# Queries ahead of values, and each batch's routing one batch later, in a causal-attention and mixture-of-experts kernel

**Trace summary.** The page is one execution under the profiler, slowest core; times in us unless marked ns, Lnnn a source line. Parts: engine busy times, 40 slices in busy tenths (PEclk is TensorE's granted clock), DMA queues, the critical chain, the costliest instruction groups (busy, mean ns, idle before and its releaser), DMA issues.

```text
span 253.8 us, 4910 instructions
## 1 busy us (share of the span) xinstructions
PE 200.2 (79%) x1316; PEld 175.7 (69%) x1316; DVE 155.2 (61%) x585; ACT 146.3 (58%) x360; POOL 128.6 (51%) x156
## 2 busy tenths in 40 slices
PE   0697878797879778885979974999999999989400
PEld 0595856566757667674848763998999999987400
DVE  2187482549845792579167882566667676641965
ACT  2675967774474636524675430488888888873000
POOL 6389794980274017501681740056676766774000
PEclk9999999599599959997799999599999999999965
DMA  7984664497026001608530223645566555201997
GB/s 226 336 223 126 174 170 140 138 296 253 0 83 250 3 0 62 257 15 328 211 107 22 83 83 86 167 146 160 175 197 187 159 153 152 83 2 16 356 363 260
DMA packets 33354, 39.64 MB, mean 156 GB/s; under 512 B 3996, under 2 KB 28464, under 8 KB 32560
## 3 DMA queue, kind: packets, MB, share of 16 engines
q1 hardware_dynamic: 27072, 26.70, 35.3%
q0 software_dynamic: 3792, 8.43, 9.0%
q10 hardware_dynamic: 2464, 4.19, 4.6%
HBM read 23.53 MB, written 17.74 MB: 163 GB/s over the span
## 4 chain that ended last, share of the span: by engine, by line
PE 44%; DVE 18%; ACT 12%; DMA 9%; issue 8%; POOL 6%; SPq 2%; ACTq 0%; POOLq 0%; DVEq 0%
PE bank L274 13%; PE bank L276 11%; PE bank L275 11%; DMA both<-expert_out 4%; PE bank L1238 4%; ACT x L530 3%; DMA expert_out<-y_sb,dest 3%; POOL w_lo L439 2%; ACT pT L588 2%; PE bank L1262 2%; DVE pT L725 2%; SPq L347 2%; DVE stats L882 1%; ACT xn L523 1%; POOL expert_out L498 1%
## 5 line engine op out<-in xcount | busy, mean ns | idle before, releaser
L498 POOL DMA_INDIRECT expert_out<-y_sb,dest x47 | 46.0, 979 | 36.3 <-ACT y_sb L676 18.5
L460 POOL DMA_INDIRECT expert_rows<-rows,slot_u x32 | 32.2, 1007 | 10.7 <-issue 9.8
L725 DVE TENSOR_TENSOR gT_lo<-bank,gT_hi 128x256 fp32r<-128x256 f32 x47 | 19.9, 424 | 22.7 <-ACT gT_hi L662 22.7
L274 PE MATMUL bank<-w_hi,gT_lo 128*128 x94 | 31.3, 333 | 0.0
L275 PE MATMUL bank<-w_lo,gT_hi 128*128 x94 | 27.2, 289 | 0.0
L276 PE MATMUL bank<-w_hi,gT_hi 128*128 x94 | 27.2, 289 | 0.0
L662 ACT ACTIVATE gT_hi<-bank 128x256 fp32r<-128x256 f32 x47 | 17.8, 378 | 10.1 <-PE bank L1238 10.0
L676 ACT ACTIVATE y_sb<-bank,gate 128x256 f32<-128x256 f32 x47 | 22.3, 475 | 1.8 <-PE bank L276 0.6
L1238 PE MATMUL bank<-ident,ring 128*128 128x128 f32 x94 | 19.0, 286 | 3.6 <-DMA ring<-expert_rows 3.2
L439 POOL TENSOR_TENSOR w_lo<-w_raw,w_hi 128x768 fp32r<-128x768 f32 x10 | 18.2, 1835 | 3.9 <-ACT w_hi L509 3.9
L666 ACT ACTIVATE sg<-bank 128x128 f32<-128x128 f32 x47 | 13.0, 278 | 10.7 <-PE bank L276 10.7
(11 more groups left out here) (223 smaller groups left out, 685.2 us busy)
## 6 DMA issues: line engine op xcount, KB each, us to landing
ring<-expert_rows SPq DMA_DIRECT2D x47, 129.0 KB, 2.2
both<-expert_out SPq DMA_DIRECT2D x8, 512.0 KB, 6.0
x2T_kept<-x2T SPq DMA_DIRECT2D x3, 1024.0 KB, 5.0
expert_rows<-rows SPq DMA_DIRECT2D x1, 2064.0 KB, 10.4
res<-in_L_attn_x_dram SPq DMA_DIRECT2D x4, 512.0 KB, 5.5
out_dram<-res ACTq DMA_DIRECT2D x8, 256.0 KB, 5.5
rows<-in_L_ffn_wg_dram SPq DMA_DIRECT2D x8, 128.0 KB, 2.2
rows<-in_L_ffn_wu_dram SPq DMA_DIRECT2D x8, 128.0 KB, 2.5
```

Of the source, the lines that this page charges most:

```text
L274: pe.matmul(acc, lo, rhi, start=first, stop=False)
L460: g.indirect_dma_start(expert_rows, bass.IndirectOffsetOnAxis(slot_u[:, c, t:t + 1], 0), rows[:, c, t, :], None).then_inc(sent, 16)
L498: g.indirect_dma_start(expert_out, bass.IndirectOffsetOnAxis(dest[:, k:k + 1], 0), y_sb[:, k, :], None, bounds_check=RESULTS - 1, oob_is_e ...
L725: return v.tensor_tensor(dst, src, hi.bitcast(F32), ALU.subtract)
```

**Old kernel.**

| what | value |
| --- | --- |
| median of three executions | 255.28 us |
| the profiled execution, its own time | 255.53 us |
| the profiled execution, its span | 253.8 us |
| mean granted TensorE clock | 0.912 |
| TensorE busy | 200.2 us (79%) |
| VectorE busy | 155.2 us (61%) |
| ScalarE busy | 146.3 us (58%) |
| GpSimd busy | 128.6 us (51%) |
| batches 1, 2, 3 in the trace (us from the span's start) | 39.4 to 70.5, 70.5 to 97.4, 97.4 to 122.5 |
| first routed tile's transpose | 157.43 |

**Task.**

```python
# x: (4, 512, 256)
def attn(x):                       # on layernorm(x), one head, causal
    q, k, v = x @ Wq, x @ Wk, x @ Wv
    s = where(causal, einsum('bqd,bkd->bqk', q, k) / sqrt(256), -inf)
    return einsum('bqk,bkd->bqd', softmax(s), v)

def ffn(x):                        # on layernorm(x); E = 16 experts, K = 2, I = 128
    shared = (silu(x @ wg_s) * (x @ wu_s) @ wd_s) * 0.1        # inner width 256
    affinity = sigmoid(x @ centroids.T)
    _, top = top_k(affinity + gate_bias, 2)
    w = affinity[top] / (affinity[top].sum(-1) + 1e-9)
    routed = sum over the two chosen e of w[e] * (silu(x @ wg[e]) * (x @ wu[e]) @ wd[e])
    return shared + routed

x = x + attn(layernorm(x))
x = x + ffn(layernorm(x))
```

**Patch.** In batches 1 to 3 TensorE makes the queries first, then the values, and the transposes of the previous batch's rows come after the first two scores; its logits come after scores 3. Batch b's choice of experts moves from the middle of batch b+1 to its end, and its ranks, places and sends move into batch b+2; the sends of batch 2 and of batch 3 both come after attention. Batch 3 has a row buffer and a slot array of its own. The shared expert is computed in the order of batches 2, 0, 1, 3, with batch 2's rows taken from `x2T` where they lie, so that one store and one load of 1 MB are gone. ScalarE's weight copies of batch 1 are put between other steps than before. TensorE multiplies constants whose results nobody reads at three places: four such products before a batch's first product, three before its last attention output, and twelve before the routed tiles.

```diff
-    x2T_kept = nc.dram_tensor("x2T_kept", (B - 1, P, 2 * KC * S), F32, kind="Internal").ap()
+    x2T_kept = nc.dram_tensor("x2T_kept", (B - 2, P, 2 * KC * S), F32, kind="Internal").ap()
+                rows_last = behind.enter_context(nc.sbuf_tensor("rows_last", [P, 2, BT, ROW], F32))
+        rows_of = [rows] * (B - 1) + [rows_last]
+        TURN = [2, 0, 1, 3]
+        V_AT = [0] + [2] * (B - 1)
+        Q_AT = [2] + [0] * (B - 1)
...
 # GpSimd
             def batch(b, first, last):
                 weights_lo(*LOWS[b])
-                if not first:
-                    name_rows(b - 1)
+                if b > 1:
+                    name_rows(b - 2)
+                    send_rows(b - 2, 0, 1)
+                    free_rows(b - 2)
                 rsqrt(b, slice(0, BT), mv2, veps2, rstd2, ln2_mv, ln2_ve, ln2_rstd)
-                if not first:
-                    send_rows(b - 1, 0, 1)
-                if not first:
-                    free_rows(b - 1)
 
             over_batches(batch)
+            name_rows(B - 2)
+            send_rows(B - 2, 0, 1)
+            pool.wait_ge(pe_o, BT * B)
             name_rows(B - 1)
             send_rows(B - 1, 0, 1)
...
 # ScalarE, a batch
+                else:
+                    queries(0)
+                    queries(1)
+                    values(0)
+                    normalized(b - 1, [0, 1])
+                    values(1)
+                    normalized(b - 1, [2, 3])
...
-                weights_hi(*{1: [14, 15]}.get(b, []))
                 exps(0)
-                weights_hi(*{1: [16]}.get(b, []))
+                weights_hi(*{1: [11]}.get(b, []))
                 exps(1)
-                weights_hi(*{1: [17]}.get(b, []))
+                rows_T(0)
+                probsT(0)
+                rows_T(1)
+                weights_hi(*{0: [6]}.get(b, []))
+                exps(2)
+                weights_hi(*{1: [12]}.get(b, []))
+                if not last:
+                    normalized_input(b + 1, [0, 1])
+                probsT(1)
+                if not last:
+                    normalized_input(b + 1, [2, 3])
+                weights_hi(*{0: [7], 1: [13, 14]}.get(b, []))
+                exps(3)
                 if not first:
                     copy_logits(b - 1)
...
+                weights_hi(*{0: [8], 1: [15]}.get(b, []))
...
                 probsT(3)
+                if not first:
+                    gates(b - 1)
+                weights_hi(*{0: [9], 1: [16]}.get(b, []))
...
+                weights_hi(*{0: [10], 1: [17]}.get(b, []))
...
 # VectorE, a batch
+                else:
+                    queries(0)
+                    queries(1)
+                    row_shift(b - 1)
+                    if b > 1:
+                        weigh(b - 2)
+                        take_ranks(b - 2)
+                        place(b - 2)
...
                 batch_stats(b)
-                if not first and not last:
-                    take_ranks(b - 1)
-                    place(b - 1)
+                if not first:
+                    choose(b - 1, (lambda: row_shift(b)) if last else None)
 
             over_batches(batch)
-            row_shift(B - 1)
+            weigh(B - 2)
             shared_hidden(0, 0)
             transposed(B - 1, a_x2T, d_x2T, x2T_lo, x2T_hi, 6, None, 0)
+            take_ranks(B - 2, 3)
+            place(B - 2)
             shared_hidden(0, 1)
+            clamped(B - 1, 3)
             shared_lo(0, 0)
+            choose(B - 1)
             shared_lo(0, 1)
-            clamped(B - 1, 3)
-            choose(B - 1)
             weigh(B - 1)
...
 # TensorE
+            def stay_awake(to, n):
+                for _ in range(n):
+                    pe.matmul(bank[:, to, :].rearrange("p (t e) -> p t e", t=BT), ones_b[:],
+                              before_b[:].unsqueeze(1).broadcast_to([P, BT, P]), start=True, stop=True)
...
+                need(pe, d_pT, BT * b)
+                if not first:
+                    stay_awake(0, 4)
                 pe.wait_ge(d_xT, KC * (b + 1))
                 if first:
+                    values()
                     pe.wait_ge(a_lo_done, 1)
                     pe.wait_ge(cen_done, 1)
+                    queries()
+                else:
+                    queries()
+                    if b > 1:
+                        rank(b - 2, bank[:, 5])
+                    values()
...
                 scores(0)
                 scores(1)
                 if not first:
-                    logits_T(b - 1)
-                pe.wait_ge(d_v, 2 * (b + 1))
+                    pe.wait_ge(ln2_done, BT * b)
+                    need(pe, ranks_read, 2 * (b - 1))
+                    for c in range(KC):
+                        transpose_rows(x2, c, 4 + c, pe_x2T)
                 probsT(0)
                 scores(2)
+                probsT(1)
+                pe.wait_ge(d_v, 2 * (b + 1))
+                attend(0)
+                scores(3)
+                if not first:
+                    logits_T(b - 1)
...
                     transpose_rows(xn, 1, 7, pe_xT)
+                stay_awake(4, 3)
                 attend(3)
...
+            up(0, 1)
+            pe.wait_ge(d_o, BT * B)
+            rank(last - 1, bank[:, 3])
...
             pe.wait_ge(a_gs, HALVES * last)
             pe.wait_ge(d_shared, 4)
+            stay_awake(4, 12)
 
             pipelined([(0, await_tile), (2, transpose_tile), (0, routed_gate_up), (-2, await_hidden), (-1, hidden_T),
```

More of the change, by code:

```diff
@@ L149, in block_causal_attention_and_moe @@
             xT = asb("xT", [P, 2, KC, S], F32R)
+            with ExitStack() as behind:
+                rows_last = behind.enter_context(nc.sbuf_tensor("rows_last", [P, 2, BT, ROW], F32))
             v_both = asb("v_both", [P, 2, BT, D], F32R)
+            behind_v = asb("behind_v", [P, 2 * BT * (ROW - D)])
             pT = asb("pT", [P, 2, 2, S], F32R)
@@ L446, in name_rows @@
                 pool.wait_ge(weights_done, b + 1)
-                g.tensor_copy(rows[:, :, :, D].bitcast(U32), result_row[:]).then_inc(rows_named, 1)
-                g.tensor_copy(rows[:, :, :, D + 1], weight[:]).then_inc(rows_named, 1)
+                g.tensor_copy(rows_of[b][:, :, :, D].bitcast(U32), result_row[:]).then_inc(rows_named, 1)
+                g.tensor_copy(rows_of[b][:, :, :, D + 1], weight[:]).then_inc(rows_named, 1)
                 pool.wait_ge(rows_named, 3 * b + 2)
@@ L459, in send_rows @@
                     for t in range(BT):
-                        g.indirect_dma_start(expert_rows, bass.IndirectOffsetOnAxis(slot_u[:, c, t:t + 1], 0),
-                                             rows[:, c, t, :], None).then_inc(sent, 16)
+                        g.indirect_dma_start(expert_rows, bass.IndirectOffsetOnAxis(slot_u[:, b // (B - 1), c, t:t + 1], 0),
+                                             rows_of[b][:, c, t, :], None).then_inc(sent, 16)
             def free_rows(b):
@@ L516, in transposed, with normalized_input @@
                     a.activation(hi[:, c, :], bank[:, at + c, :], ACT.Copy).then_inc(mine, 1)
-            def normalized_input(b):
+            def normalized_input(b, tiles=range(BT)):
                 act.wait_ge(ln1_shift, b + 1)
                 need(act, pe_xT, KC * b)
-                for t in range(BT):
+                for t in tiles:
                     at = BT * b + t
@@ L524, in normalized_input, with normalized @@
                                  scale=rstd1[:, at:at + 1]).then_inc(ln1_done, 1)
-            def normalized(b):
+            def normalized(b, tiles=range(BT)):
                 act.wait_ge(ln2_shift, b + 1)
                 need(act, rows_copied, 2 * b)
-                for t in range(BT):
+                for t in tiles:
                     a.activation(x2[:, t, :], res[:, BT * b + t, :], ACT.Identity, bias=shift2[:, t:t + 1],
@@ L560, in batch, with values, queries @@
             def batch(b, first, last):
-                need(act, pe_o, BT * b)
-                for n in range(2):
+                def values(n):
+                    need(act, pe_o, BT * b)
                     act.wait_ge(pe_v, 2 * b + n + 1)
-                    a.activation(v_hi[:, 2 * n:2 * n + 2, :].rearrange("p t d -> p (t d)"), bank[:, n, :],
+                    a.activation(v_hi[:, 2 * n:2 * n + 2, :].rearrange("p t d -> p (t d)"), bank[:, V_AT[b] + n, :],
                                  ACT.Copy).then_inc(a_v, 1)
[L566 to L569, removed]
+                def queries(m):
                     act.wait_ge(pe_qT, KC * b + m + 1)
[L571 to L575, removed]
+                    a.activation(qT_hi[:, m, :], bank[:, Q_AT[b] + m, :], ACT.Copy).then_inc(a_qT, 1)
+                if first:
+                    values(0)
+                    values(1)
+                    weights_hi(3)
+                    queries(0)
+                    queries(1)
+                    weights_hi(4, 5)
+                else:
+                    queries(0)
```

(117 more changed lines are left out.)

60 lines of the change are left out of this document (22 added, 38 removed).

**Predicted.** TensorE was taken to set attention's pace but often starve, with idle time and lowered clock costing about 30 us. 255.3 - 12.5 + 1.5 = 244.3 us, 8 in 10 between 237.5 and 250.5.

**Outcome.** The edit saved 3.0% of the run time.

The changed kernel takes 248.36 us (median of four executions, 245.81 to 249.93) against 255.03 us (254.57 to 256.18) for the kernel before on the same chip: a ratio of 0.9698, 95% interval 0.9602 to 0.9795. One of the changed kernel's four executions (249.93 us) counts as one in a slower state, and the ratios in this document leave such executions out: the other three have a median of 247.33 us. By the medians of all executions it is 6.7 us less, inside the predicted range and 4 us above the predicted time. The profiled execution took 249.39 us, with a span of 247.6 us; the span before was 253.8 us, 6.2 us longer.

The account below looks back on a forecast made before the run.

Parts of the forecast that it names:

- The attention gain: Batches 1 to 3: 4.5 us from spreading ScalarE's weight copies, 3 and 2.5 us from queries first and the moved expert choice.
- the choice no longer holds VectorE in mid-softmax: Batches 2 and 3: with the expert choice moved, VectorE's softmax runs on; counted within their 3 and 2.5 us.
- Batch 2, predicted 3 us shorter: Batch 2 of attention: row normalization of 2.08 us runs beside other products once queries come first; 3 us, fewer half-clock stretches included.
- case for slower: Sixteen sends bind the tile loads and queries wait for ScalarE's row copies: 258 us; slower by over 0.5% had chance 0.05.
- The charge for the end of attention: After attention: 1.5 us charged for seven spare products per batch and two batches' rows sent back to back.
- the sends end 2 us later relative to attention: Between attention and first tile load: sends may end 2 us later and still fit the gap from 148.40 to 155.12.
- The spare products ahead of the routed tiles: Routed start, 7.6 us at clock 0.55: twelve spare products cover most of the wait, returning 2.5 of 3.4 us lost.
- Gains of 12.5 us: Attention batches 1 to 3 (4.5, 3 and 2.5 us) and the routed start (2.5 us) taken together.
- costs of 1.5 us: The single charge, covering seven spare products per batch and the two batches' sends back to back after attention.

**Why the prediction was right about the direction and too high about the gain.**

**The main cause.** The kernel is 6.7 us faster (255.03 to 248.36 us) because two attention batches got shorter: from the end of one batch's statistics to the next, batch 1 went from 29.7 to 23.2 us and batch 3 from 26.9 to 21.3 us, and attention as a whole ended 10.0 us earlier. About half of this is idle time of TensorE that is gone (6.0 to 2.6 us in batch 1, 5.7 to 2.5 in batch 3). The other half is its clock, 1.00 in both where it was 0.79 and 0.88; it stayed at 1.00 without any of the spare products too.

In batch 3 this takes two parts of the change together. With the queries moved ahead of the values and the row transposes behind the scores, but the routing left in mid-softmax, the first row maximum came 2.5 us earlier. Yet the choice of experts still ended right ahead of the last one (19.8 us into the batch, 19.6 before): the batch took 27.1 us, and the kernel 260.6 us, 1.9% more than before. With everything but the queries' move, batch 3 took 25.0 us and the kernel 262.6 us. Together the batch took 21.3 us. In batch 1 the place of ScalarE's weight copies decides: put back ahead of and between its first softmax steps, they made it 31.0 us and the kernel 251.4 us.

**The attention gain, point by point.** The prediction took 4.5, 3 and 2.5 us from batches 1, 2 and 3, 10 in all. Measured were 6.5 us less, 1.5 us more and 5.6 us less: 10.7 us, less 0.7 us lost by batch 0. The sum was right by luck, as no part of it was. It treated the moves as gains that add up; they don't. The queries' move is worth nothing in batch 3 while the choice stands in mid-softmax, and 3.7 us once it is out. The prediction's claim that the choice no longer holds VectorE in mid-softmax was true and was the other half of the same gain.

**Batch 2, predicted 3 us shorter, was 1.5 us longer.** Spreading the copies delayed the last weight splits, the last weight load and the 2 MB fill of the row lists issued behind that load, from 50.6 to 57.7 us. ScalarE's row copy waits for both the last split and the fill, and the query copies stand behind it in program order. ScalarE did nothing for 7.5 us; the last split was done after 2.4 of them, so that 5.1 were for the fill alone. With the copies put back, batch 2 took 23.1 us and not 28.1. With the fill alone issued earlier it took 26.0 us: the fill is 2.1 of these 5.0 us, and no run takes apart the other 2.9. The Trainium skill says of these engines that their order is kept (PSUM — Partial Sum Buffer, section Engine vs sequencer instructions): ScalarE's, VectorE's and GpSimd's queues are strict first in, first out. The trace agrees: ScalarE did nothing for those 7.5 us, while finished query products lay ready from 63.2 us. The prediction had named this way, queries waiting for ScalarE's row copies, as part of its case for slower, and had not priced it in the sum.

**The charge for the end of attention was mis-sized.** 1.5 us were charged for spares and for the two batches' sends; from the end of attention to the first tile load it was 3.6 us more (34.2 to 37.8 us). The prediction let the sends end 2 us later relative to attention. They ended 6.2 us later (34.6 us after it, 28.5 before). They did not hold the first load, which started at 148.7 us, 3.2 us behind the last send and 6.1 us behind the product that makes the table (6.2 before), held by reading the table. But that is luck in part: the table was 3.7 us later too, and with the first load 34.2 us after attention, as before, the sends would have ended too late for it.

What was missed is the other end: batch 1's sends moved into batch 3 and ahead of the last reciprocal root in GpSimd's program. The last of them landed at 113.1 us, after 6.9 us beside the 2 MB that ScalarE was loading back, and held both this root and ScalarE's row copy. The last normalization started 4.5 us after its statistics, not 2.0. That is 2.5 of the 3.6 us. The other 1.1 us are not taken apart; TensorE ran at a clock of 0.51 from 118 to 125 us, behind that wait, where the kernel before had 0.81 in the 7 us after attention.

**The spare products ahead of the routed tiles cost more than they saved.** The prediction had them return 2.5 us of the half clock at the routed start. The first 7.6 us did run at 1.00, not 0.55, and the routed stage was 2.0 us shorter than before (71.5 to 69.4 us). But without any spare product it was 70.4 us, with a clock of 0.78 in its first 7.6 us, so that they saved 1.0 us. The prediction also counted them as filling a wait. They start only when the shared expert's last sum is done and stand ahead of the first transpose in TensorE's program, which came 4.6 us after the first load; it was 2.3 us before, and 2.1 us without spare products. Without any of the 36 spare products the kernel took 247.3 us, no more than with them; attention ended 1.6 us later then, which made up for the rest.

**The balance.** Gains of 12.5 us were predicted and 12.1 us measured on the spans (10.0 in attention, 2.0 in the routed tiles, 0.1 at the end); costs of 1.5 us were predicted and 5.9 us measured (3.6 and 2.3). The term that failed is the costs.

**What stays open.** The runs do not separate the four products ahead of a batch from the three in it and the twelve at the end. The queries' move was not tried apart from that of the transposes and the logits with the routing in mid-softmax: there the last scores were themselves 2.3 us later than in the changed kernel, and the choice held the last row maximum for 2.5 us more. How much of batch 1's gain comes from the copies by themselves is known only with all else changed: the copies' move was not tried alone. The changed kernel's executions lie between 245.8 and 249.9 us, those of the kernel before on the same chip between 254.6 and 256.2; the wider spread was not explained.

**What to carry to other kernels.**

When several waits of one batch end close together, a reordering that removes one of them is worth nothing, or less, until the next is gone too: write down for each version when the first and the last step of the softmax start, and judge the moves together. When work is moved to a later place in an in-order engine's program, follow what waits for it and what is issued behind it, transfers on other queues included; here 7.8 us won in one batch gave back 5.0 us in the next, 2.1 of them through a fill behind a weight load. Products that keep the clock up belong where they end before the awaited data come. No run here placed them so; put after the wait's trigger, the twelve delayed the first routed tile by 2.6 us and saved 1.0.

**What the runs showed of the hardware that was not expected.**

Twelve spare products of 512 columns took 2.75 us when they began 1.4 us after TensorE's last work, at a granted clock of 1.00 in that stretch. With the fill of the row lists issued earlier they began 2.7 us after it and took 4.44 us, at a mean of 0.59: the remedy for the half clock itself paid for the half clock. One such product was 0.43 us from start to start in the second case while the clock was low, and 0.23 us on average in the first. The Trainium skill gives 426.7 and 215.7 ns for 512 columns at 1.2 and 2.4 GHz (TensorE: Matmul & The Clock Gate, section Wait — 56ns, not 53.3ns?). The traces agree within 0.02 us.

In the run without any spare product batches 1 and 3 stayed at a clock of 1.00. TensorE was idle there for 4.1 of 23.3 us and 2.4 of 21.2 us; batch 2, with 6.7 of 29.2 us, had 0.88. In the kernel before, with 6.0 of 29.8 us and 5.7 of 26.9 us, batches 1 and 3 had 0.79 and 0.88. In these batches the clock stayed up where TensorE had less idle time, without help.
